# Attention over 32 pairs: scores three pairs ahead instead of two, maxima turned a pair earlier and at the fourth step, six stack buffers instead of four

**Profile.** How to read it: one execution, slowest core, us unless ns; L and a number is a source line. 1 busy time by engine, 2 the same in 40 slices (tenths; PEclk the granted TensorE clock), 3 DMA queues, 4 the chain that set the end, 5 groups by cost and what they waited for, 6 DMA issues and landing times. The chain is left out here.

```text
span 2127.9 us, 33710 instructions
## 1 busy us (share of the span) xinstructions
PE 1796.1 (84%) x12659; PEld 906.2 (43%) x12659; DVE 1222.3 (57%) x2376; ACT 860.9 (40%) x1466; POOL 330.2 (16%) x770
## 2 busy tenths in 40 slices
PE   6799999966877887769998687999379999599996
PEld 3344444422333334435554433444245555255554
DVE  3433333347998995467885411112747887288883
ACT  2122222245222212336776132333127777167773
POOL 0011111110000000033222011121014223033231
PEclk8799999977998997779999689999669999799998
DMA  5250000000000000113111353000023111121111
GB/s 180 39 119 1 0 0 0 1 0 0 0 0 0 0 0 0 50 55 98 64 61 48 107 110 41 0 0 0 9 73 102 62 62 54 55 68 65 61 64 56
DMA packets 85109, 91.09 MB, mean 43 GB/s; under 512 B 10410, under 2 KB 64044, under 8 KB 84052
## 3 DMA queue, kind: packets, MB, share of 16 engines
q1 hardware_dynamic: 84948, 88.94, 14.6%
HBM read 64.61 MB, written 23.72 MB: 42 GB/s over the span
## 5 line engine op out<-in xcount | busy, mean ns | idle before, releaser
L1103 ACT ACTIVATE att_prob<-att_scoresT 128x512 f32<-128x512 f32 x864 | 474.5, 596 | 228.1 <-PE att_scoresT L1046 214.0
L1137 DVE CUSTOM_DVE_ANT_0 att_masked_row<-att_wide,mask 128x640 bf16<-128x640 f32 (+3 forms) x384 | 392.7, 1023 | 90.8 <-PE att_wide L1029 90.2
L1046 PE MATMUL att_scoresT<-a_qs,a_ks 128*128 128x128 bf16 (+3 forms) x1824 | 330.5, 270 | 19.1 <-DMA a_qs<-att_rows_m 11.8
L392 PE MATMUL moe_down<-moe_hid,m_moe_down 128*128 128x512 f32 x512 | 261.8, 598 | 0.0
L1061 PE MATMUL att_out<-att_prob,att_vh 128*9 128x128 f32 x6912 | 225.4, 274 | 2.9 <-ACT att_prob L1103 2.9
L1137 DVE CUSTOM_DVE_ANT_0 att_masked_row<-att_narrow,mask 128x128 bf16<-128x128 f32 (+3 forms) x384 | 187.2, 487 | 66.7 <-PE att_narrow L1029 66.7
L445 DVE TENSOR_TENSOR moe_hid<-moe_relu,moe_up 128x512 f32<-128x512 f32 x128 | 87.9, 687 | 224.4 <-ACT moe_relu L413 224.4
L1029 PE MATMUL att_wide<-a_ks,a_qs 125*128 125x512 bf16 (+3 forms) x768 | 208.8, 354 | 0.0
L1046 PEld LDWEIGHTS att_scoresT<-a_qs,a_ks 128*128 128x128 bf16 x1824 | 135.8, 98 | 155.1 <-ACT att_prob L1103 47.8
L1061 PEld LDWEIGHTS att_out<-att_prob,att_vh 128*9 128x9 f32 x6912 | 169.9, 90 | 33.6 <-issue 20.3
L458 POOL TENSOR_TENSOR x<-x,moe_wout 128x512 f32<-128x512 f32 x64 | 83.9, 1311 | 644.8 <-DVE moe_wout L427 373.1
(11 more groups left out here) (279 smaller groups left out, 1968.3 us busy)
## 6 DMA issues: line engine op xcount, KB each, us to landing
moe_comb<-comb SPq DMA_DIRECT2D x16, 1024.0 KB, 25.0
a_qs<-q_parts SPq DMA_DIRECT2D x96, 144.0 KB
a_ks<-k_parts SPq DMA_DIRECT2D x96, 144.0 KB
ctx<-att_ctx SPq DMA_DIRECT2D x96, 128.0 KB, 4.2
k_parts<-a_k_parts SPq DMA_DIRECT2D x20, 256.0 KB, 3.7
q_parts<-a_q_parts SPq DMA_DIRECT2D x18, 256.0 KB, 3.2
m_moe_up<-in_moe_up SPq DMA_DIRECT2D x2, 2048.0 KB, 10.0
m_moe_down<-in_moe_down SPq DMA_DIRECT2D x2, 2048.0 KB, 14.5
```

The lines of the kernel that those rows point to most:

```text
L392: ins = nc.tensor.matmul(down[:, e % 2, :], w_down[:, k * P:(k + 1) * P], hid[:, k % (2 + LAG), :], start=c == 0, stop=c == FC - 1)
L1046: last = nc.tensor.matmul(st[:, n % 2, t * P:(t + q1 - q0) * P], ks[u % BUFS][:, kt * P:(kt + 1) * P], qs[u % BUFS][:, q0 * P:q1 * P], sta ...
L1103: nc.scalar.activation(prob[:, n % SLOTS, :], st[:, n % 2, :], ACT.Exp).then_inc(exp_done, 1)
L1137: nc.vector.tensor_tensor_reduce(masked_row[:, n % ROWS, 0:(qt + 1) * P], ps[:, 0:(qt + 1) * P], mask[:, SEQ - (qt + 1) * P:SEQ], -1.0, FL ...
```

**Old kernel.**

- median of 3 runs: 2130.89 us (2120.09 to 2133.6)
- profiled execution: 2129.67 us, span 2127.9 us
- share of the span: PE, DVE, ACT, POOL: 84%, 57%, 40%, 16%
- one attention pair, steady: 7.15 us
- mean granted TensorE clock: 0.909 of full
- PE, DVE, ACT busy from 1880 to 2050 us: 164.7, 138.3, 124.7 of 170 us

**Task.**

```python
scores = jnp.einsum('bhqd,bhkd->bhqk', q, k) * scale      # layer 2 adds ALiBi slopes * distance
scores = jnp.where(causal_mask, finfo.min, scores)
weights = jax.nn.softmax(scores, axis=-1)
out = jnp.einsum('bhqk,bhkd->bhqd', weights, v)
...
ctx = _causal_attn(q, k, v)                    # layer 3, first
q2 = conv(ctx)                                 # kernel width 3
ctx2 = _causal_attn(q2, k, v)                  # layer 3, second
```

**Patch.** The scores run three pairs ahead, so three pairs of scores are made before the loop. `turn_max` of pair u+2 is issued in step 3 of pair u, ahead of that step's scores (a wide row); DVE copies the rows after its third row maximum, ahead of the fourth, as before. The rows of a pair are then sent a whole pair earlier than they were. The q and k stacks have 6 buffers instead of 4; the v buffers stay 4. The stage's loops lose their grouping by 8 pairs, which had been unrolled already, and the counters' head starts; the waits keep their meaning. New waits in `turn_max` keep the turned tile and the two row buffers safe.

```diff
-BUFS = 4
+BUFS = 6
+VBUFS = 4
...
-    AHEAD = 2
-    STEP = 8
+    AHEAD = 3
+    TURN = 2
...
             sp.wait_ge(stored, n_stored)
             for u in range(BUFS):
-                load(0, u)
-            max_rows(0, 0)
...
+                load(u)
+            for u in range(TURN):
+                max_rows(u)
+            for u in range(PAIRS):
+                if u + TURN < PAIRS:
+                    max_rows(u + TURN)
...
+                if u + BUFS < PAIRS:
+                    sp.wait_ge(scoreT_done, (u + 1) * NG)
+                    load(u + BUFS)
+                store(u)
...
-            split_max(0)
-            split_max(1)
+            for u in range(AHEAD):
+                split_max(u)
...
-            def turn_max(base, u):
-
-                pe.wait_ge(parts_done, base + u + 1)
+            def turn_max(u):
+
+                pe.wait_ge(parts_done, u + 1)
+                if u >= TURN:
+                    pe.wait_ge(ctx_done, u - TURN)
                 if u:
-                    pe.wait_ge(ctx_done, base + u)
+                    pe.wait_ge(rows_done, u)
...
-                    pe.wait_ge(rows_done, base + min(u + 2, STEP + more))
-                    pe.wait_ge(ctx_done, base + u + 1)
+                    pe.wait_ge(rows_done, min(u + TURN + 1, PAIRS))
+                    if u:
+                        pe.wait_ge(ctx_done, u)
...
-            def before():
-                for u in range(AHEAD):
-                    for g in range(QT):
-                        if u and g == 2:
-                            turn_max(0, u - 1)
-                        scores(0, 0, u, g)
...
+            for u in range(AHEAD):
+                for g in range(QT):
+                    if g == 2 and 0 < u <= TURN:
+                        turn_max(u - 1)
+                    scores(u, g)
+            for n in range(LAG):
+                scoresT(0, n)
+            for n in range(PAIRS * NG):
+                u, g = divmod(n, NG)
+                if g == 3 and u + TURN < PAIRS:
+                    turn_max(u + TURN)
+                if u + AHEAD < PAIRS and g < QT:
+                    scores(u + AHEAD, g)
+                if n + LAG < PAIRS * NG:
+                    scoresT(*divmod(n + LAG, NG))
+                if g + 1 in BURST_AT:
+                    pv(u, BURST_AT.index(g + 1))
...
             for u in range(PAIRS + AHEAD):
                 for g in range(QT):
                     if u < PAIRS:
-                        row_max(0, u, g)
-                    if g == 2 and 0 < u <= PAIRS:
-                        take_rows(0, u - 1)
+                        row_max(u, g)
+                    if g == 2 and 0 < u <= TURN:
+                        take_rows(u - 1)
+                    if g == 2 and u >= AHEAD and u - AHEAD + TURN < PAIRS:
+                        take_rows(u - AHEAD + TURN)
```

More of the change, by code:

```diff
@@ L881, in attention_stage @@
         parts, rows_m = s.sb("parts", [P, 2, P], BF16), s.sb("rows_m", [3 * QT, 2, P], BF16)
-        prob, vh, ctx = s.sb("prob", [P, SLOTS, CH]), s.sb("vh", [P, BUFS, VW]), s.sb("ctx", [P, 2, CTX_COLS])
+        prob, vh, ctx = s.sb("prob", [P, SLOTS, CH]), s.sb("vh", [P, VBUFS, VW]), s.sb("ctx", [P, 2, CTX_COLS])
         stack_in = [s.sem(f"stack_in{i}") for i in range(BUFS)]
@@ L895, in attention_stage, with load @@
         block = s.block()
[L897 to L902, removed]
         @block.sync
         def _(sp):
-            def load(base, u):
-                at = base * HD + u * HD
+            def load(u):
                 sp.dma_start(qs[u % BUFS][0:QROWS, :],
-                             q_dram[bass.ds(at * 3, 3 * HD), :].unsqueeze(0).to_broadcast([3, 3 * HD, SEQ])
+                             q_dram[u * 3 * HD:(u + 1) * 3 * HD, :].unsqueeze(0).to_broadcast([3, 3 * HD, SEQ])
                              ).then_inc(stack_in[u % BUFS], 16)
-                k = k_dram[bass.ds(at * KPARTS, 3 * HD), :]
+                k = k_dram[u * KPARTS * HD:u * KPARTS * HD + 3 * HD, :]
                 sp.dma_start(ks[u % BUFS][0:QROWS, :],
@@ L917, in load, with max_rows @@
                     sp.dma_start(qs[u % BUFS][QROWS:rows, :],
-                                 alibi_q[bass.ds(base * ALIBI + u * ALIBI, ALIBI), :]).then_inc(stack_in[u % BUFS], 16)
-            def max_rows(base, u):
-                sp.wait_ge(rows_done, base + u + 1)
+                                 alibi_q[u * ALIBI:(u + 1) * ALIBI, :]).then_inc(stack_in[u % BUFS], 16)
+            def max_rows(u):
+                sp.wait_ge(rows_done, u + 1)
                 sp.dma_start(qs[u % BUFS][MAX_ROW:P, :].rearrange("r (q t) -> r q t", t=P),
@@ L924, in max_rows, with store @@
                              rows_m[:, u % 2, :]).then_inc(row_in[u % BUFS], 16)
[L926 to L945, removed]
+            def store(u):
+                sp.wait_ge(ctx_done, u + 1)
+                sp.dma_start(ctx_dram[u * P:(u + 1) * P, :], ctx[:, u % 2, :]).then_inc(ctx_stored[u % 2], 16)
@@ L947, in _ @@
             sp.wait_ge(stored, n_stored)
             for u in range(BUFS):
-                load(0, u)
-            max_rows(0, 0)
-            body(0, 0, STEP, first=True)
-            for it in range(1, PAIRS // STEP):
-                body(it * STEP, it, STEP if it + 1 < PAIRS // STEP else 0)
+                load(u)
[4 more added lines that the diff above has]
+                    max_rows(u + TURN)
+                for n, x in enumerate(late):
+                    if u == 2 * n + 3:
+                        sp.wait_ge(late_split, n + 1)
+                        x.store(sp, 1, late_stored)
+                if u + BUFS == HEADS and late:
+                    sp.wait_ge(late_stored, n_late)
+                if u + BUFS < PAIRS:
+                    sp.wait_ge(scoreT_done, (u + 1) * NG)
+                    load(u + BUFS)
+                store(u)
@@ L954, in _ @@
             for i in range(2):
-                sp.wait_ge(ctx_stored[i], PAIRS // 2 * 16 + 16)
+                sp.wait_ge(ctx_stored[i], PAIRS // 2 * 16)
         @block.gpsimd
@@ L959, in _, with mask_diagonal @@
             step = Steps(pool, pool_step)
-            def mask(u, g):
-                pool.wait_ge(exp_done, u * NG + g + 1 + 2)
+            def mask_diagonal(u, g):
+                pool.wait_ge(exp_done, u * NG + g + 1)
                 tile = prob[:, (u * NG + g) % SLOTS, :].rearrange("p (t q) -> p t q", q=P)
@@ L968, in take_v @@
             def take_v(u):
-                if u >= BUFS:
-                    pool.wait_ge(pv_done, BURSTS * (u - BUFS + 1) + 4)
-                nc.gpsimd.tensor_copy(vh[:, u % BUFS, :], v_tok[:, u // HEADS, u % HEADS, :, :]).then_inc(v_taken, 1)
+                if u >= VBUFS:
+                    pool.wait_ge(pv_done, BURSTS * (u - VBUFS + 1))
+                nc.gpsimd.tensor_copy(vh[:, u % VBUFS, :], v_tok[:, u // HEADS, u % HEADS, :, :]).then_inc(v_taken, 1)
             def split_max(u):
@@ L996, in _ @@
             pool.wait_ge(cleared, 2)
-            split_max(0)
-            split_max(1)
+            for u in range(AHEAD):
+                split_max(u)
             for u in range(PAIRS):
-                mask(u, 0)
-                mask(u, 1)
+                mask_diagonal(u, 0)
+                mask_diagonal(u, 1)
                 if u + 1 < PAIRS:
@@ L1013, in _, with scores @@
             pe.wait_ge(cleared, 2)
-            def scores(base, it, u, g):
+            def scores(u, g):
                 n, qt = u * QT + g, ORDER[g]
@@ L1019, in scores @@
                 if g == 0:
-                    pe.wait_ge(stack_in[u % BUFS], it * (STEP // BUFS * n_in) + (u // BUFS + 1) * n_in)
+                    pe.wait_ge(stack_in[u % BUFS], (u // BUFS + 1) * n_in)
                 if g % 2 == 0 and n >= 2:
-                    pe.wait_ge(max_done, base * QT + n - 1)
+                    pe.wait_ge(max_done, n - 1)
                 if g % 2 and n >= 4:
-                    pe.wait_ge(max_done, base * QT + n - 3)
+                    pe.wait_ge(max_done, n - 3)
                 width = (qt + 1) * P
@@ L1030, in scores, with scoresT @@
                 last.then_inc(score_done, 1)
-            def turn_max(base, u):
-                pe.wait_ge(parts_done, base + u + 1)
+            def turn_max(u):
+                pe.wait_ge(parts_done, u + 1)
+                if u >= TURN:
+                    pe.wait_ge(ctx_done, u - TURN)
                 if u:
-                    pe.wait_ge(ctx_done, base + u)
+                    pe.wait_ge(rows_done, u)
                 nc.tensor.transpose(turned_max, parts[:, u % 2, :], ident_b).then_inc(turned, 1)
-            def scoresT(base, it, u, g):
+            def scoresT(u, g):
                 n = u * NG + g
                 if g == 0:
-                    pe.wait_ge(row_in[u % BUFS], it * (STEP // BUFS * 16) + (u // BUFS + 1) * 16)
-                pe.wait_ge(exp_done, base * NG + n + 1)
+                    pe.wait_ge(row_in[u % BUFS], (u // BUFS + 1) * 16)
```

(56 more changed lines are left out.)

**After the run.** Slower: a run takes 1.1% more time than it did.

The kernel after took 2151.68 us, median of 4 runs (2143.07 to 2152.32), against 2126.76 us of the kernel before on the same chip: ratio 1.0108, 95% interval 1.0062 to 1.0153. By the ratio it is slower by 1.1%, 23 us; the two medians lie 24.9 us apart. The profiled execution took 2152.32 us (span 2150.6 us, before 2127.9 us).

A forecast was written before the change was run, and what follows sets the result against it. No engine full; a loop of context read, exponentials and transposed scores sets the 7.15 us period. Third pairs cost 4.3 us per stage, 13 in all, against 9.7 saved: 3 us slower, 2134 us, 2116 to 2146 in 8 of 10.

The forecast's parts named there:

- the third pair of scores: Before each stage's loop: a third pair, with ScalarE idle, adds about 6.6 us, 4.3 us per stage after give-backs, 13 in all.
- given back in three places: Per stage: rows in place at loop start about 0.6 us, TensorE at full clock about 1.0, last pair without scores 0.6.
- The shorter end: At the end of each stage: one more pair runs without scores, giving back about 0.6 us.
- the full clock at the loop's start: At each loop's start: TensorE already at its full clock, giving back about 1.0 us.
- "about nothing" in a steady pair: In steady pairs of 7.15 us: removing the waits for the maxima's DMA and the turn gains about nothing.
- The reasoning on the DMA wait: Steady pair: without the 0.43 us wait for the maxima's DMA, TensorE would idle at the second transposed scores for an exponential.
- The reasoning on the turn: Steady pair: the turn's wait for GpSimd is harmless, since the group behind it waits for ScalarE's exponentials.
- the long stalls: In the attention stages: long waits for the maxima's DMA behind loads and late stores vanish, saving some 9 to 10 us.
- The way to the other side: Steady pairs: if TensorE's order holds the period, 0.2 us gained in each of 90 pairs, 2115 us; faster by over 1% 0.13.

**Why the prediction was wrong.**

The prediction was 2134 us, 3 us slower, with a range up to 2146 us; it took 2151.68 us, 23 us (1.1%) slower. The main cause is that two more stack buffers are filled and loaded before an attention can begin. It was nowhere in the sum: these transfers cost 17.8 us ahead of the first loads and 12.7 us between them and the first context reads. A second step failed the other way: a steady pair became 0.13 us shorter, 11.0 us in all, where about nothing was expected.

**Missed: the transfers of two more buffers.** The prediction counted the change of the loop and never asked what BUFS = 6 does outside it. With six buffers in the old loop, and nothing else of the change, the kernel took 2164.03 us against 2121.46 us, 43 us more. With the transfers of the two extra buffers moved behind the first maxima, and all else of the change kept, it took 2124.04 us (ratio 1.0013). With five buffers instead of six it took 2121.74 us (1.0017). The loss has two places:

- The constant rows of each buffer are sent at the start of the projection stage ahead of the first and second attention. Those of q move at 25 GB/s, with a DMA share of about one engine of 16, 4.3 us a buffer, and the last parts of the stores of k and q landed 5.0 us after the last of them. SP, held up in its issues, sent the stores of k 10 us later in the stage (18.3 us after its beginning instead of 8.35), and the last store landed 10.2 us later in it. The first loads came 17.8 us later over two stages.
- The loads of the two extra buffers (pairs 4 and 5) stood ahead of the first maxima in the queue. At 76 GB/s a pair takes 4 us; TensorE waited 2.19 us for the maxima (0.62 before, with a pair less to make first) in the first attention, and its clock stayed low into the first pair. From the first load to the first context read a stage took 37.0 us on average; with five buffers it took 32.8 us. That is 12.7 us over three stages.

The trace before already showed both: the constants' issues of the fourth buffer took 4.3 us (2.27 and 2.07), the loads ran at the same 76 GB/s, and TensorE already waited 0.62 us for the first maxima, 1 us after the loads of four pairs had ended. Timeline of SP, kernel before:

```profile
888.75 2.27 SPq L857 DMA_DIRECT2D a_ks<-in_k_rest  x1
891.07 2.07 SPq L858 DMA_DIRECT2D a_qs<-in_q_rest  x1
893.48 6.67 SPq L787 DMA_DIRECT2D k_parts<-a_k_parts  x5
```

SP was free at 893.14 and DVE's last part of k was ready at 893.45, so the constants of four buffers just didn't delay the issue of the stores. They did delay their landing: from 906 to 911 us, with all stores issued by 902.8, data moved at 26 GB/s with a DMA share of 0.07, and the first load waited for that until 911.26. So the constants of any further buffer had to come on top in the first attention, with their full price.

**Right in size where the transfers keep up: the third pair of scores.** The prediction took 6.6 us for it, less 2.3 us given back in three places, 4.3 us a stage. With five buffers, where the maxima come in time, the way from the first load to the first context read is 13.3 us longer over three stages than before, 4.4 us each. With six buffers, but only four of them loaded ahead of the first maxima, it is 14.5 us longer, 4.8 us each; so the load of a fifth buffer is no part of it. The shorter end gives back 0.57 us a stage, 0.6 was expected: 3.9 to 4.3 us remain. In the kernel after this pair cost next to nothing of its own: with two pairs ahead and six buffers the same way took 110.6 us over the three stages, with three pairs 111.1 us, since TensorE would have waited for the maxima in any case.

**Wrong in the kernel after: the full clock at the loop's start.** About 1 us a stage was to come back because the third pair would leave TensorE at its full clock. The granted clock in the kernel after (stretch, length, busy us and instructions of PE, PEld, DVE, ACT and POOL, clock, DMA share, GB/s) was half, the 1.2 GHz level, until 956 us:

```profile
950.00:954.00 4.00, 2.86 (x15) 1.70 (x16) 0.90 (x5) 1.80 (x4) 2.49 (x8) 0.50 0.02 5
954.00:956.00 2.00, 2.00 (x8) 0.85 (x7) 1.57 (x6) 1.38 (x3) 1.91 (x2) 0.50 0.00 0
956.00:961.00 5.00, 4.98 (x94) 3.13 (x93) 3.57 (x10) 3.06 (x6) 0.92 (x1) 0.94 0.06 6
```

TensorE had been idle for 2.19 us before. Its first group of transposed scores started at 950.98, and the first context read came 10.1 us later. With five buffers, without that wait, it was 8.5 us, and the clock rose with the loop's start:

```profile
937.00:941.00 4.00, 3.59 (x13) 1.16 (x12) 3.57 (x12) 0.00 (x0) 0.00 (x0) 0.50 0.10 34
941.00:945.00 4.00, 3.52 (x38) 1.86 (x40) 3.66 (x14) 3.58 (x7) 2.49 (x8) 0.96 0.00 0
```

With the clock up early and without the 0.62 us of waiting, this start is 1.4 us shorter than before (9.25 us from the first group of transposed scores to the context read, in the first attention); 1.6 us were expected of the two together. So the term holds only when the transfers keep up.

**Half wrong: "about nothing" in a steady pair.** The period fell from 7.15 to 7.02 us. The reasoning on the DMA wait held: with the turn put back to step 2 and the maxima still sent a pair early, the period was 7.15 us without any such wait. The reasoning on the turn failed. I said that the group of transposed scores behind it waits for ScalarE anyway. The kernel before:

```profile
2008.87 0.23 PE L1037 MATMUL att_out<-ident_b,att_parts 128*128 128x128 bf16 x1 [0.15 <-POOL att_parts L986]
2008.88 0.10 PEld L1029 LDWEIGHTS att_narrow<-a_ks,a_qs 125*128 125x128 bf16 x1
2008.93 0.27 PE L1029 MATMUL att_narrow<-a_ks,a_qs 125*128 125x256 bf16 x1
...
2009.05 0.38 PE L1046 MATMUL att_scoresT<-a_qs,a_ks 128*128 128x512 bf16 x1
```

The turn waits for GpSimd until 2008.87, a row of scores follows it, and the transposed scores start at 2009.05, 1.13 us after the context read at 2007.92. In the kernel after the row comes first, and the turn goes behind the transposed scores:

```profile
2026.53 0.27 PE L1016 MATMUL att_narrow<-a_ks,a_qs 125*128 125x256 bf16 x1
...
2026.88 0.39 PE L1036 MATMUL att_scoresT<-a_qs,a_ks 128*128 128x512 bf16 x1
...
2027.11 0.22 PE L1026 MATMUL att_out<-ident_b,att_parts 128*128 128x128 bf16 x1
2027.17 0.49 PE L1016 MATMUL att_wide<-a_ks,a_qs 125*128 125x512 bf16 x2
```

The transposed scores start at 2026.88, 0.98 us after the context read at 2025.90, and now it is ScalarE that they wait for:

```profile
2026.88 0.10 PEld L1036 LDWEIGHTS att_scoresT<-a_qs,a_ks 128*128 128x128 bf16 x1 [0.42 <-ACT att_prob L1091]
```

So before, the turn and the row behind it held them up 0.15 us beyond ScalarE. This is the gain: ScalarE's five exponentials take 2.76 us where they took 2.88, so a gap between them, which the merged line hid, is gone. It is worth 3.7 us a stage, 11.0 us in all. The way to the other side that the prediction named, that TensorE's order holds the period (0.2 us in each of 90 pairs), was thus partly true.

**Right: the long stalls.** 9 to 10 us were expected from the vanished waits behind loads and late stores, and 9.7 stood in the sum, though its own readings (5.7, 2.3 and 0.9 us over 220.3) add up to 8.9. With the turn in step 2 the three attentions took 10.6 us less from first to last context read than before; 8.8 of it are the stalls, 1.7 the shorter ends.

The sum that the runs support: +17.8 for the constants, +12.7 for loads in front of the first maxima, +13.3 for the third pair of scores, -1.7 for the shorter ends, -8.8 for the stalls, -11.0 for the turn: 22.3 us, against 22.2 us measured over the three attentions and the starts ahead of them. The split of the start between its second and third term comes from the run with five buffers; with the extra transfers behind the first maxima it would be 11.6 and 14.5.

**What to carry to other kernels.**

A deeper prefetch has a price before the first use: count every transfer that is issued once per buffer, with the rate at which the queue takes it, and look at what is queued behind it, up to its landing and not only up to its issue. Issue the transfers of extra buffers behind the first small transfer that the critical path waits for. A merged line of a timeline can hide a gap of 0.1 us per round, so before a wait is called harmless, look at the single instructions behind it. A gain in the loop has to pay for the longer start: with the extra transfers late or with five buffers (ratios 1.0013 and 1.0017) the kernel only came level with the one before.

**What the runs showed of the hardware that was not expected.**

The rate of a transfer depended strongly on which transfer it was, all of them on the same queue. The kernel after, three stretches (stretch, length, busy us and instructions of PE, PEld, DVE, ACT and POOL, clock, DMA share, GB/s): the constants (while SP is held in the issue for the fifth buffer), the loads, and the stores of the parts of k and q.

```profile
896.00:900.00 4.00, 4.00 (x34) 3.70 (x32) 3.41 (x4) 2.73 (x5) 0.00 (x0) 1.00 0.07 25
...
930.00:948.00 18.00, 12.81 (x37) 3.47 (x38) 15.11 (x45) 0.00 (x0) 1.57 (x8) 0.50 0.20 76
911.00:917.00 6.00, 0.00 (x0) 0.00 (x0) 0.00 (x0) 0.00 (x0) 0.00 (x0) 0.50 0.98 327
```

The constants moved 25 GB/s with a DMA share of 0.07, near one engine of 16; the loads 76 GB/s with 0.20, near three; the stores 327 GB/s with 0.98, all sixteen. The Trainium skill ("DMA: Bandwidth & Descriptors", section on why a DMA increments its semaphore by 16) states how many DMA engines a copy uses: the largest number up to 16 that divides the slowest dimension of both sides. By that rule the 53 constant rows of q go over one engine, and the q loads, written as 3 copies of 24 rows, over three. The shares and the rates of these two, 1 to 3.0, agree with it. No run here changed the shape of a transfer, so the rule itself was not tested.
